# Graph attention, then dense attention, on one core: a reordered start and a regrouped end

## The diff under test

- x of batch 0 is the first load issued, ahead of the two weight matrices of layer 1; it was issued after the weights, the small constants and the adjacency. Each weight matrix has a semaphore of its own. The splits of the weights into high and low parts on ACT and DVE move into the first slot, behind the layer norm (`weights`) and behind the transposed input (`gate_weights`).
- Two of batch 0's four gate tiles are computed in the first slot, between the `rows` and `qbT` steps; the second of them goes into the bank `ps_o[1]`.
- For the last batch of layer 2, the residual is loaded and gets its bias one slot earlier, in another buffer. Its four projections use four banks: the six matmuls of head pairs 0 and 1 for every tile first, then the three of pair 2. Each row tile is stored by itself.
- In every batch of layer 2, the spread of the inverse denominators becomes two DMAs of 64 partitions in place of one of 128.

```diff
-            sp.dma_start(stage[:, 0], w...).then_inc(weights_in, 16)
-            sp.dma_start(stage[:, 1], h_w...).then_inc(weights_in, 16)
+            sp.dma_start(xin[0][:, :, :], x[0, :, :].rearrange("(t p) d -> p t d", p=P)
+                         ).then_inc(x_in.sem(FIRST), 16)
+            sp.dma_start(stage[:, 0], w...).then_inc(w_in, 16)
+            sp.dma_start(stage[:, 1], h_w...).then_inc(hw_in, 16)
...
+            def weights():                                   # ScalarE, after front_norm
+                act.wait_ge(w_in, 16)
+                act.activation(w_hi[:, :, :], stage[:, 0], ACT.Identity).then_inc(const_hi, 1)
...
+            def weights():                                   # VectorE, after front_shift
+                dve.wait_ge(const_hi, 1)
+                dve.tensor_tensor(w_lo[:, :, :], stage[:, 0], w_hi[:, :, :], ALU.subtract).then_inc(const_lo, 1)
...
+                    if att is None and f is not None and pr == 4:      # TensorE, first slot
+                        gates(f, 0, 1)
-                    gates(att)
+                    gates(att, *(range(2, NT) if att.index == 0 else range(NT)))
...
-                act.dma_start(rdn_all[g % 2][:, :],
-                              rdn_rows[g, :, :].rearrange("(a o t) n -> a o (t n)", a=2, o=1).broadcast_to([2, AE, N])
-                              ).then_inc(rdn_in[g].sem, 16)
+                for a in range(2):
+                    act.dma_start(rdn_all[g % 2][HALF[a], :],
+                                  rdn_rows[g, NT * a:NT * (a + 1), :].rearrange("(o t) n -> o (t n)", o=1)
+                                  .broadcast_to([AE, N])).then_inc(rdn_in[g].sem, 16)
...
+            def project_last(b):
+                pe.wait_ge(max_done.sem, max_done.done(b, AH * NT))
+                for t in range(NT):
+                    project_pairs(b, t, range(APAIRS - 1))
+                for t in range(NT):
+                    project_pairs(b, t, range(APAIRS - 1, APAIRS))
...
+            def store_last(b):
+                for t in range(NT):
+                    sp.wait_ge(res_done.sem, res_done.done(b, t + 1))
+                    sp.sem_inc(alone_sp, 1)
+                    sp.dma_start(out[b.index, t * P:(t + 1) * P, :], sums(b)[:, t]).then_inc(last_stored, 16)
```

More of the change, by code:

```diff
@@ L530, in graph_phase @@
         ps_f = [ctx.enter_context(nc.psum_tensor(f"g_ps_f{i}", [P, 512], F32)) for i in range(3)]
-        weights_in, consts_in = sem("weights_in"), sem("consts_in")
+        w_in, hw_in, consts_in = sem("w_in"), sem("hw_in"), sem("consts_in")
         const_made = sem("const_made")
@@ L608, in wait_bank, with gate_bank @@
                 pe.wait_ge(done.sem, done.done(batch, count if n >= 0 else count - done.per_batch))
+        def gate_bank(batch, t):
+            return ps_o[1] if (batch.index, t) == (0, 1) else bank("z", t)
         G_AHEAD = 2
@@ L622, in _ @@
                 sp.sem_inc(s.sem, s.credit)
-            sp.dma_start(stage[:, 0], w.rearrange("(k p) n -> p k n", p=P)).then_inc(weights_in, 16)
-            sp.dma_start(stage[:, 1], h_w.rearrange("(k p) n -> p k n", p=P)).then_inc(weights_in, 16)
+            sp.dma_start(xin[0][:, :, :], x[0, :, :].rearrange("(t p) d -> p t d", p=P)
+                         ).then_inc(x_in.sem(FIRST), 16)
+            sp.dma_start(stage[:, 0], w.rearrange("(k p) n -> p k n", p=P)).then_inc(w_in, 16)
+            sp.dma_start(stage[:, 1], h_w.rearrange("(k p) n -> p k n", p=P)).then_inc(hw_in, 16)
             sp.wait_ge(const_made, 3)
@@ L641, in load @@
                              ).then_inc(adj_in.sem(batch), 16)
+                if batch.index == 0:
+                    return
                 sp.wait_ge(h0_done.sem, h0_done.done(batch, -NT))
@@ L811, in _, with gate_weights @@
             load_consts()
[L812 to L816, removed]
+            def weights():
+                act.wait_ge(w_in, 16)
+                act.activation(w_hi[:, :, :], stage[:, 0], ACT.Identity).then_inc(const_hi, 1)
+            def gate_weights():
+                act.wait_ge(hw_in, 16)
+                act.activation(hw_hi[:, :, :], stage[:, 1], ACT.Identity).then_inc(const_hi, 1)
+                act.wait_ge(const_made, 5)
+                act.activation(identb[:, :], ident[:, :], ACT.Identity).then_inc(const_hi, 1)
             def front_cast(f):
@@ L870, in gates @@
                     act.wait_ge(z_ready.sem, z_ready.done(f, t + 1))
-                    act.activation(gate[:, t], bank("z", t)[:, 0:D], ACT.Tanh, scale=0.5
+                    act.activation(gate[:, t], gate_bank(f, t)[:, 0:D], ACT.Tanh, scale=0.5
                                    ).then_inc(gate_done.sem, 1)
@@ L954, in slot @@
                             step(f, *args)
+                    if att is None and f is not None and pr == 0:
+                        weights()
                     if att is not None and pr > 0:
@@ L964, in slot @@
                             step(f, *args)
+                    if att is None and f is not None and pr == 0:
+                        gate_weights()
                     lead(at, pr)
@@ L974, in _ @@
             pe.wait_ge(const_made, 5)
-            pe.wait_ge(const_hi, 3)
-            pe.wait_ge(const_lo, 6)
-            pe.wait_ge(consts_in, 16 * 14)
             def split_product(out, pairs, bias=None):
@@ L1001, in front_adjT @@
                     wait_bank(pe, f, "adjT", m)
+                    if f.index == 0:
+                        pe.wait_ge(const_hi, 3)
                     out = bank("adjT", m)[:, 0:N // 2].bitcast(BF16)
@@ L1011, in front_linear @@
                 pe.wait_ge(lo_done.sem, lo_done.done(f, KT))
+                if f.index == 0:
+                    pe.wait_ge(const_lo, 5 if name == "h" else 8)
                 for t in tiles:
-                    wait_bank(pe, f, name, t)
+                    out = gate_bank(f, t) if name == "z" else bank(name, t)
+                    if out is not ps_o[1]:
+                        wait_bank(pe, f, name, t)
                     cols = slice(t * P, (t + 1) * P)
-                    split_product(bank(name, t)[:, 0:D],
+                    split_product(out[:, 0:D],
                                   [(hT_hi[:, k, cols], hT_lo[:, k, cols], r_hi[:, k], r_lo[:, k])
@@ L1022, in front_h, with gates @@
                 front_linear(f, "h", tiles, w_hi, w_lo, h_ready)
-            def gates(f):
-                front_linear(f, "z", range(NT), hw_hi, hw_lo, z_ready)
+            def gates(f, *tiles):
+                front_linear(f, "z", tiles, hw_hi, hw_lo, z_ready)
             def mean(f):
@@ L1046, in front_rows @@
                 pe.wait_ge(thT_done.sem, thT_done.done(f, KT))
+                if f.index == 0:
+                    pe.wait_ge(consts_in, 16 * 14)
                 for k in range(KT):
@@ L1089, in slot @@
                             pe.wait_ge(h2_done.sem, h2_done.done(att, 2))
+                        if (att.index, pr) == (0, 1):
+                            pe.wait_ge(gate_done.sem, gate_done.done(att, 2))
                         pe.wait_ge(oT_done.sem, oT_done.done(att, pr - 1))
@@ L1120, in _, with gate_weights @@
             dve.memset(ones_r[:, :].bitcast(F32), 1.0).then_inc(const_lo, 1)
[L1121 to L1131, removed]
+            def weights():
+                dve.wait_ge(const_hi, 1)
+                dve.tensor_tensor(w_lo[:, :, :], stage[:, 0], w_hi[:, :, :], ALU.subtract).then_inc(const_lo, 1)
+            def gate_weights():
+                dve.wait_ge(const_hi, 2)
+                dve.tensor_tensor(hw_lo[:, :, :], stage[:, 1], hw_hi[:, :, :], ALU.subtract).then_inc(const_lo, 1)
+                dve.wait_ge(const_made, 3)
+                dve.wait_ge(consts_in, 16 * 14)
+                dve.tensor_copy(hb_rows[:, :], hb32[:, :]).then_inc(const_lo, 1)
+                dve.wait_ge(const_lo, 7)
+                dve.tensor_tensor(hb_rows[32:33, :], hb32[32:33, :], hb_rows[32:33, :], ALU.subtract
+                                  ).then_inc(const_lo, 1)
+                dve.wait_ge(const_lo, 8)
             def front_norm(f):
@@ L1272, in slot @@
                                 step(f)
+                        if (att, pr, part) == (None, 0, 3) and f is not None:
+                            weights()
+                        if (att, pr, part) == (None, 1, 2) and f is not None:
+                            gate_weights()
                         if (pr, part) == (0, 0) and att is not None:
@@ L1331, in dense_phase @@
         out_stored = Steps(sem("out_stored"), 16)
+        last_in, last_stored = sem("last_in"), sem("last_stored")
         hi_done, lo_done, qk_ready, qk_hi, qk_lo = le.hi_done, le.lo_done, le.qk_ready, le.qk_hi, le.qk_lo
@@ L1346, in dense_phase @@
         rdn_out = Steps(sem("rdn_out"), 64 * APAIRS)
-        rdn_in = [Steps(sem(f"rdn_in{g}"), 16) for g in range(APAIRS)]
+        rdn_in = [Steps(sem(f"rdn_in{g}"), 32) for g in range(APAIRS)]
```

(59 more changed lines are left out.)

## The computation

```python
# layer 1, 12 heads of 32, h = relu(layernorm(x))
h = einsum('bnd,ade->bane', feat_in, W);  th = tanh(h)
attn = leaky(th @ w_src + swap(th @ w_dst)); softmax over the neighbours in adj
gate = sigmoid(feat_in @ H_w.T + H_b)
x = x + gate * elu(attn @ h + b) + (1 - gate) * feat_in
# layer 2, 6 heads of 64, h = relu(layernorm(x))
probs = softmax(q @ k.T / 8 + (0 where adj else -9e15))
x = x + (probs @ v) @ Wf + bf
```

## The kernel as it stood

| what | value |
|---|---|
| timed runs, median | 1899.35 us |
| profiled execution | 1899.63 us, span 1897.1 us |
| PE busy | 1803.0 us (95% of the span) |
| DVE, ACT, POOL busy | 1539.0, 1104.7, 535.7 us |
| load of x of one batch, 768 KB, from issue to landing (median of 16) | 6.4 us |
| store of the last output, issued at | 1893.17 us |

### One profiled run, no edit

How to read it: one execution, slowest core, us unless ns; L and a number is a source line. 1 busy time by engine, 2 the same in 40 slices (tenths; PEclk the granted TensorE clock), 3 DMA queues, 4 the chain that set the end, 5 groups by cost and what they waited for, 6 DMA issues and landing times.

```text
span 1897.1 us, 30015 instructions
## 1 busy us (share of the span) xinstructions
PE 1803.0 (95%) x9360; PEld 1180.0 (62%) x9360; DVE 1539.0 (81%) x2973; ACT 1104.7 (58%) x2488; POOL 535.7 (28%) x478
## 2 busy tenths in 40 slices
PE   4999999999999999978899999999999999999996
PEld 3555555555555555536567776777777767776774
DVE  3788899999998998867688878887888788878763
ACT  4444555454454544527576766776677667766652
POOL 0000011111111011005435543554355435543100
PEclk9999999999999999989999999999999999999999
DMA  3333534334353333323342343234323432343021
GB/s 91 123 140 140 194 140 141 140 140 157 140 205 119 130 142 126 131 95 115 116 138 75 121 150 131 81 120 151 126 86 119 153 115 92 124 153 95 23 65 63
DMA packets 110832, 232.79 MB, mean 123 GB/s; under 512 B 11650, under 2 KB 73620, under 8 KB 110676
## 3 DMA queue, kind: packets, MB, share of 16 engines
q1 hardware_dynamic: 93396, 205.31, 31.3%
q10 hardware_dynamic: 17280, 25.58, 4.9%
HBM read 154.32 MB, written 63.95 MB: 115 GB/s over the span
## 4 chain that ended last, share of the span: by engine, by line
PE 85%; DVE 5%; issue 4%; ACT 4%; DMA 2%; POOL 0%; ACTq 0%; SPq 0%; DVEq 0%; POOLq 0%
PE g_ps_o L1096 18%; PE a_ps_f L1605 16%; PE a_ps_o L1672 10%; PE g_ps_f L987 9%; PE a_ps_p L1659 9%; PE a_ps_m L1605 6%; PE a_ps_s L1648 4%; PE a_ps_s L1649 4%; DVE g_prob L1225 3%; PE g_ps_t L1069 3%; PE g_ps_f L1048 2%; DMA a_rdn_all<-rdn_rows_scratch 1%; PE a_ps_f L1612 1%; PE g_ps_f L995 1%; ACT g_thT L865 1%
## 5 line engine op out<-in xcount | busy, mean ns | idle before, releaser
L1225 DVE SCALAR_TENSOR_TENSOR g_prob<-g_g_all,g_qb,g_adjT 128x512 f32<-128x512 f32 x768 | 539.8, 774 | 61.5 <-PE g_ps_o L1096 60.3
L1096 PE MATMUL g_ps_o<-g_prob,g_h 128*33 128x512 f32 x1536 | 377.9, 605 | 8.7 <-DVE g_prob L1225 8.7
L1737 DVE CUSTOM_DVE_ANT_0 a_prob<-a_ps_s,a_mask 128x512 f32<-128x512 f32 x384 | 250.0, 688 | 154.6 <-PE a_ps_s L1649 153.1
L1542 ACT ACTIVATE a_prob<-a_prob,a_neg_max 128x512 f32<-128x512 f32 x384 | 274.5, 716 | 161.8 <-DVE a_neg_max L1737 159.8
L1096 PEld LDWEIGHTS g_ps_o<-g_prob,g_h 128*33 128x33 f32 x1536 | 89.1, 111 | 238.3 <-issue 157.5
L1672 PE MATMUL a_ps_o<-a_probT,a_v 128*64 128x512 f32 x768 | 207.0, 618 | 0.7 <-DVE a_context L1762 0.7
L1659 PE MATMUL a_ps_p<-a_ident,a_prob 128*128 128x128 f32 x1536 | 202.3, 274 | 0.7 <-ACT a_probT L1548 0.5
L1659 PEld LDWEIGHTS a_ps_p<-a_ident,a_prob 128*128 128x128 f32 x1536 | 179.2, 141 | 31.8 <-ACT a_probT L1548 4.4
L770 POOL TENSOR_TENSOR g_rstd<-g_mv,a_minus_half 128x4 f32<-128x4 f32 x16 | 19.3, 1205 | 631.4 <-DVE g_mv L1145 616.1
L398 ACT ACTIVATE a_half<-a_ps_f,a_b_cols 64x512 fp32r<-64x512 f32 x192 | 131.1, 683 | 91.4 <-PE a_ps_f L1605 86.6
L1648 PE MATMUL a_ps_s<-a_half,a_half 128*128 128x512 f32 x384 | 154.9, 404 | 10.0 <-DMA a_half<-a_half 6.3
(11 more groups left out here) (153 smaller groups left out, 3656.6 us busy)
## 6 DMA issues: line engine op xcount, KB each, us to landing
g_g_all<-g_rows_scratch SPq DMA_DIRECT2D x96, 512.0 KB, 5.9
raw_scratch<-g_raw SPq DMA_DIRECT2D x16, 794.0 KB, 3.5
a_raw<-raw_scratch SPq DMA_DIRECT2D x16, 794.0 KB, 6.2
g_xin<-x SPq DMA_DIRECT2D x16, 768.0 KB, 6.4
h_scratch<-g_h SPq DMA_DIRECT2D x16, 768.0 KB, 3.4
gate_scratch<-g_gate SPq DMA_DIRECT2D x16, 768.0 KB, 5.7
a_gate<-gate_scratch SPq DMA_DIRECT2D x16, 768.0 KB, 8.5
a_h<-h_scratch SPq DMA_DIRECT2D x16, 768.0 KB, 9.9
```

The source lines that it names most:

```text
L1096: pe.matmul(ps_o[pr % 2][64 * a:64 * a + GE + 1, :], h2[att.parity][:, m, h], prob[:, n % 8], start=m == 0, stop=m == NT - 1).then_inc(pro ...
L1225: dve.scalar_tensor_tensor(out=prob[:, n % 8], in0=g_all[:, g_slot(b, pr) + a], scalar=qb[p][:, m, h:h + 1], in1=adjT[p][:, m], op0=ALU.ma ...
L1542: act.activation(tile, tile, ACT.Exp, bias=neg_max[:, h, t:t + 1], scale=-1.0, accum_out=den[:, h, t:t + 1]).then_inc(exp_done.sem, 1)
L1737: dve.tensor_tensor_reduce(out=prob[:, prob_slot(b, g, t, a)], in0=ps_s[a][:, :], in1=mask[b.parity][:, t], scale=-1.0 / AE ** 0.5, scalar ...
```

## Measured

The edit saved 1.4% of the run time.

The changed kernel takes 1873.46 us (median of 4 runs, 1872.47 to 1874.45) beside 1898.78 us for the kernel before on the same chip: ratio 0.9863, 95% interval 0.9846 to 0.988. The profiled execution took 1874.03 us, its span is 1871.7 us.

A forecast was written before the change was run, and what follows sets the result against it. TensorE was taken to bound the middle and chains of latency both ends. Start 6, first gap 3.5 and end 11 sum to 20.5 us, less 0.5 for extra issues on ACT: 1879 us, range 1874 to 1885.

The forecast's parts named there:

- Loading x first: Start of the kernel: with x issued first the statistics run 6.7 us earlier; about 6 us left as gain.
- the split of w: Start, now between the norm and the low parts of hT: charged 0.9 us.
- The first gap: Before the qbT transposes: twenty gate matmuls fill PE's 5.14 us wait; PE free some 5 us sooner, 3.5 us kept.
- The spread: End of the kernel: the last spread falls from 9.05 us to 6 with the residual's load gone, a gain of 3 us.
- The last projections: End: twelve matmuls plus residual adds, 3.5 us for 11.5, gain 8 us, less 1 for PE's own partial products.
- the store: End of the kernel: the smaller last store takes 1 us less.
- The remark that more would come if the clock stayed high: End of the kernel: some more than the 11 us gained if the clock stays high; no size given.
- The middle: Between the two ends: TensorE-bound, nothing changes but extra DMA issues on ACT, which cost 0.5 us.
- 24 us as the danger: 48 spreads: second issue, about 0.5 us each, delays ACT's evacuations and PE waits; about 1903 us; chance of slower 0.02.

## Review

### Why the prediction was right in its direction and short in its size

**The main cause.** The 25 us come from the two ends of the kernel, and most from the last one: from the last attention matmuls to the end the kernel took 25.1 us before and 11.5 after. Three things make up these 13.7 us. The spread of the softmax denominators over the partitions takes 3.8 us instead of 9.1 (5.3 us), mostly because it became two DMAs of 64 partitions and in smaller part because the residual's load no longer goes just ahead of it. Twelve matmuls, at the full clock, are left to start after the last context where 36 were (6.9 us from the split context to the last residual: 11.55 before, 4.63 after). The last store is a quarter of the size (1.5 us: from the end of the last residual to the end of the span 4.0 before, 2.5 after). With the new end but the spread still one DMA, and the old start, the kernel took 1887.3 us against 1898.69; the full change with the spread put back to one DMA took 1878.8 against 1873.46.

**The sum.** The prediction's terms were 6 us for loading x first, 3.5 for the gate tiles in the first gap, 11 for the end and a loss of 0.5 in the middle: 20. In the traces they were 6.8, 2.7, 13.7 and a gain of 2.2: 25.4. So the start as a whole came out as forecast (9.55 us for 9.5) by two errors that offset each other, which is luck, and the shortfall lies half in the end and half in the middle.

**Loading x first: right.** The prediction took 6.7 us from the load less 0.9 for the split of w, which moves into the chain, so about 6. With that part alone the kernel took 1892.33 us against 1898.69, 6.4 us less. In the full change the statistics came 6.2 us and the first product 5.65 us earlier, so the split of w cost 0.6. That the products behind it would reach the higher clock sooner, which brings the lead to 6.8 us in the second slot, was not in the sum.

**The first gap: the lead was right in the slot, and did not show in the time.** The prediction took 3.5 us for moving two gate tiles into TensorE's first wait, with VectorE's probabilities as the limit. The lead in the trace is 2.6 to 2.8 us, and that limit is the one that shows: the first eight probability tiles start when the spread of g has landed, 51.92 us before and 51.94 with the gate tiles moved, and only the wait of 2.51 us for TensorE behind them is gone. But the kernel with the gate tiles alone took 1898.77 us (ratio interval 0.9988 to 1.0006), and with x first and the gate tiles together 1893.43, no better than the 1892.33 with x first alone. The old serial end can hide such a lead: its four projections ran at 1.82 or 3.23 us each, by the clock that TensorE was granted after idling through the spread, and in the trace with both parts of the start all four were slow. Whether the gate tiles have a part in that is not shown. What the tiles are worth beside the new end, which has no such wait, was not run by itself.

**The spread: the failed step.** The prediction put the 9.05 us of the last spread down to the residual's load just ahead of it, and took 6 us with that load gone. With the load gone and the spread still one DMA it took 7.59 us with the old start and 6.95 with the new; with the load in place and the spread in two it took 4.8; with both it took 3.8. So the split is worth 3.2 to 4.2 us of the duration and the load 1.0 to 2.1. The term of 3 us should have been 5.3, and its reason was wrong in the main: that the spread was slow by its own shape was not weighed. The single DMA kept a tenth of the DMA engines busy, at some 50 GB/s, and had a leading dimension of 2. Not all of the 5.3 us can show as time beside the other parts, since TensorE's partial products cover part of a longer spread too: with the split taken out of the full change the end's stretch grew by 1.6 us.

**The last projections: right; the store: short by half a microsecond.** The prediction took 8 us less 1 for TensorE's partial products, which is 7; it was 6.9. The smaller last store was taken at 1 us and gave 1.5. The lines before, from the low part of the last context in the timeline and the last residual in the chain (the span ends at 1897.1 us):

```profile
1880.79 0.75 DVE L1768 SCALAR_TENSOR_TENSOR a_c_lo<-a_context,a_b_cols,a_c_hi 128x512 fp32r<-128x512 f32 x1 [0.79 <-ACT a_c_hi L1533]
...
1892.53 0.56 DVE a_res L1775
```

The remark that more would come if the clock stayed high points to what the kernel before could lose besides: one slow projection in its profile, four in another trace with the same end.

**The middle: wrong sign, the second step that failed.** The prediction charged 0.5 us for 48 more DMA issues on ScalarE, with 24 us as the danger. In the trace of the full change, TensorE's matmuls wait for ScalarE nowhere in layer 2. The split saves time there, which the prediction did not count: at the second context of layer 2 VectorE waited 4.0 us for a spread in the kernel before. Its timeline:

```profile
924.19 0.69 DVE L1762 TENSOR_TENSOR a_context<-a_ps_o,a_rdn_all 128x512 f32<-128x512 f32 x1 [4.03 <-DMA a_rdn_all<-rdn_rows_scratch]
```

The wait stands in all five other traces of a single DMA too (4.0 to 4.2 us), and in neither trace of two. From the first context of layer 2 to the fifth the full change gains 1.6 us on the kernel before, and the kernel with only the spread split 1.5; the five others lie between -0.6 and +0.4. The rest of the 2.2 us between the ends is two differences of the profiled execution of before. At the change of phase, from the last qb copy to the first context, the full change gained 2.0 us, and the six traces of partial changes gained -0.6 to +1.4 without a pattern by what was in them. Later 1.2 to 1.6 us are lost again in all seven, at a collision that the profile of before happens to miss. The timeline of after, in the slot of the last batch:

```profile
1804.01 3.48 POOL L1524 TENSOR_TENSOR a_res<-a_res,a_bf_all 128x1536 f32<-128x1536 f32 x1 [49.59 <-DMA a_res<-x_scratch]
1804.19 3.85 DVE L1856 SCALAR_TENSOR_TENSOR a_c_lo<-a_context,a_b_cols,a_c_hi 128x512 fp32r<-128x512 f32 x1
```

The timeline of before, in the same slot:

```profile
1817.48 0.75 DVE L1768 SCALAR_TENSOR_TENSOR a_c_lo<-a_context,a_b_cols,a_c_hi 128x512 fp32r<-128x512 f32 x1
...
1818.06 3.52 POOL L1477 TENSOR_TENSOR a_res<-a_res,a_bf_all 128x1536 f32<-128x1536 f32 x1 [50.35 <-DMA a_res<-x_scratch]
```

VectorE's subtraction is the low part of a context. Where GpSimd's add starts 0.18 us ahead of VectorE's subtraction, that takes 3.85 us, until just after the add has ended; where it starts 0.58 us behind, 0.75 us. The Trainium skill, page "SBUF — State Buffer", section "Who interferes with whom", says that a VectorE instruction with two inputs in SBUF waits for the whole of a GpSimd instruction that reads SBUF and came first; the trace agrees (0.75 and 3.85 us).

**What stays open.** The four parts alone (x first, the gate tiles, the end, the split of the spread) gain 6.4, -0.1, 11.4 and 2.6 us, 20.3 in sum, and together they gain 25.3. In the end's stretch, the end and the split together save some 1.3 us more than the two apart (13.7 beside 10.2 and 2.3, from the high part of the last batch's second context to the end). The collision, which each trace pays but that of before, is counted four times in the sum and once in the whole, which would be 3.7 us. The two make 5.0 us, beside 5.7 between the spans of the traces (19.7 in sum, 25.4 together); how often the timed runs of the kernel before escape the collision was not measured. Nor was the shape of the spread changed within one DMA: that its leading dimension, and not the number of DMAs, sets its pace rests on the packets and the busy share of the DMA engines.

### What to carry to other kernels

Before a slow small DMA is put down to the traffic ahead of it, look at the share of the engines it keeps busy: here it was a tenth for 7 us, which pointed to its own shape, and a split along the leading dimension of 2 brought it from 7.0 to 7.6 us down to 3.8. At a serial end, give TensorE the independent part of the last products during the wait, in banks of their own, and make the wait no longer than that work: here both the products and the low clock then went from what follows, while with the wait 2.0 us longer than the work the matmuls behind it were slow again. A lead won early in a kernel is a gain only if nothing later, such as a wait with a clock that falls, can take it back; time it alone, and look at more than one trace of a kernel whose end scatters.

### What the runs showed of the hardware that had not been expected

- A broadcast of 256 KB to 128 partitions took 6.95 to 7.59 us as one DMA with a leading dimension of 2, with nothing large ahead of it, and 3.8 us as two DMAs of 64 partitions, the second issue included.
- Nine matmuls of 384 columns took 1.82 us or 3.23 us at the same place in the program, by the clock granted after an idle stretch. Over the last stretch that clock was 1.00 in the new end, 0.83 in the kernel before and 0.58 in one trace with the old end.
- A VectorE instruction of 0.75 us with two SBUF inputs took 3.5 to 3.85 us in seven traces of eight, when GpSimd's add of 3.5 us had begun 0.2 to 0.5 us ahead of it.
